# Top-32 attention: where GpSimd joins the masked scores of two units

## The edit

In an odd unit GpSimd now waits for the four masks of head 0 alone (`masked` at 8u + 4), runs its four joining additions back to back, then waits for the masks of head 1 (8u + 8) and runs the four additions of head 1. Before, it waited for all eight masks and ran joining and head additions in turns. Even units are as before, and no operation is added or taken away. The repeated wait on 8u + 4 inside the loop is already met after its first time.

```diff
                 for u in range(UNITS - 1):
 
+                    if u % 2:
+                        for c in range(4):
+                            pool.wait_ge(masked, 8 * u + 4)
+                            sa = slot(u, 0)[:, quarter(c)]
+                            nc.gpsimd.tensor_tensor(sa, sa, slot(u - 1, 0)[:, quarter(c)], ALU.add).then_inc(joined, 1)
                     pool.wait_ge(masked, 8 * u + 8)
                     for c in range(4):
                         sa = slot(u, 0)[:, quarter(c)]
                         if u % 2:
-                            nc.gpsimd.tensor_tensor(sa, sa, slot(u - 1, 0)[:, quarter(c)], ALU.add).then_inc(joined, 1)
                             pool.wait_ge(joined, 4 * (u // 2) + c + 1)
                         nc.gpsimd.tensor_tensor(sa, sa, slot(u, 1)[:, quarter(c)], ALU.add).then_inc(added, 1)
```

## The program it belongs to

```python
s = einsum("bqhd,bkhd->bhqk", x @ Wq, ctx @ Wk) * 32 ** -0.5     # (4, 4, 256, 4096)
least = top_k(s, 32)[0][..., -1:]                                # the 32nd score of a row
p = where(s >= least, exp(s - max), 0) / den                     # den: sum over the 32 kept
c = p.mean(heads) @ ctx                                          # (4, 256, 192)
```

## Baseline

| what | before |
|---|---|
| median of three runs | 3194.37 us |
| the profiled execution's own time | 3180.09 us |
| its span | 3178.2 us |
| granted TensorE clock, mean over the span | 0.862 |
| busy over the span: PE, DVE, ACT, POOL | 2501.1, 1600.1, 1040.1, 848.9 us |
| busy from 60 to 600 us: PE, DVE, ACT, POOL | 378.71, 474.21, 307.48, 206.68 us |

### One profiled run, no edit

The page is one execution under the profiler, slowest core; times in us unless marked ns, Lnnn a source line. Parts: engine busy times, 40 slices in busy tenths (PEclk is TensorE's granted clock), DMA queues, the critical chain, the costliest instruction groups (busy, mean ns, idle before and its releaser), DMA issues. The chain is left out here.

```text
span 3178.2 us, 60262 instructions
## 1 busy us (share of the span) xinstructions
PE 2501.1 (79%) x24642; PEld 1689.3 (53%) x24642; DVE 1600.1 (50%) x3452; ACT 1040.1 (33%) x1271; POOL 848.9 (27%) x477
## 2 busy tenths in 40 slices
PE   5687786440577585978999999999998589998588
PEld 3444353410524363346766676677675347777366
DVE  4988989648431444015445444444551445544442
ACT  4465655302202121113344334333432023333111
POOL 0433345100000000002666566566565100000000
PEclk9677677665588797989999999999999689999689
DMA  3020101000000101030010010010000200000342
GB/s 108 15 66 31 50 31 40 3 19 10 14 7 27 42 2 30 0 75 1 2 41 1 2 41 1 2 26 16 1 2 1 81 1 3 3 3 3 161 188 104
DMA packets 63445, 99.68 MB, mean 31 GB/s; under 512 B 8199, under 2 KB 48923, under 8 KB 58829
## 3 DMA queue, kind: packets, MB, share of 16 engines
q1 hardware_dynamic: 62988, 95.77, 9.7%
q0 software_dynamic: 192, 0.13, 0.0%
HBM read 94.76 MB, written 1.05 MB: 30 GB/s over the span
## 5 line engine op out<-in xcount | busy, mean ns | idle before, releaser
L1806 POOL TENSOR_TENSOR ctx_total<-ctx_total,ctx_pT 128x1024 f32<-128x1024 f32 x240 | 565.0, 2354 | 351.5 <-ACT ctx_pT L2003 349.7
L1969 DVE TENSOR_REDUCE ctx_tops<-ctx_sc 128x1 f32<-128x512 f32 x512 | 329.3, 686 | 274.9 <-PE ctx_sc L1894 270.5
L2003 ACT ACTIVATE ctx_pT<-ctx_work 128x1024 f32<-128x1024 f32 x256 | 262.2, 1024 | 542.3 <-PE ctx_work L1853 536.4
L1825 PE MATMUL ctx_acc<-ctx_pT,ctx_v 128*64 128x256 f32 x2048 | 278.2, 392 | 1.2 <-DVE ctx_o_all L1957 1.1
L1853 PE MATMUL ctx_work<-ctx_qT,ctx_kT 64*128 64x256 f32 x2048 | 263.0, 376 | 0.0
L482 DVE MAX8 topk_cand<-topk_s 128x8 f32<-128x128 f32 x1024 | 226.3, 278 | 22.1 <-ACT topk_s L666 21.6
L1853 PEld LDWEIGHTS ctx_work<-ctx_qT,ctx_kT 64*128 64x128 f32 x2048 | 196.2, 188 | 33.9
L1881 PEld LDWEIGHTS ctx_proj<-ctx_wv,ctx_ctxR 64*128 64x128 f32 x3072 | 191.1, 189 | 19.6 <-DVE ctx_v L1981 13.1
L1881 PE MATMUL ctx_proj<-ctx_wv,ctx_ctxR 64*128 64x128 f32 x3072 | 195.5, 274 | 7.0 <-DVE ctx_v L1981 4.8
L1867 PE MATMUL ctx_proj<-ctx_ctxR,ctx_wk 64*128 64x256 f32 x1536 | 192.1, 384 | 4.0 <-ACT ctx_kTb L2009 3.1
L352 POOL TENSOR_TENSOR topk_s<-topk_s 128x1024 f32<-128x1024 f32 x60 | 141.7, 2378 | 190.4 <-DVE topk_s L570 188.2
(11 more groups left out here) (611 smaller groups left out, 4211.3 us busy)
## 6 DMA issues: line engine op xcount, KB each, us to landing
moe_w<-in_moe_w_dram SPq DMA_DIRECT2D x32, 1024.0 KB, 7.7
topk_ctxc<-in_ctxT_dram SPq DMA_DIRECT2D x64, 192.0 KB, 3.0
topk_ctx<-in_ctx_dram SPq DMA_DIRECT2D x4, 3072.0 KB, 13.8
ctx_ctxR<-in_ctxT_dram SPq DMA_DIRECT2D x64, 192.0 KB, 3.8
mlp_w<-in_L_xattn_W_dram SPq DMA_DIRECT2D x2, 1024.0 KB
branches_vw<-in_lat_ws_dram SPq DMA_DIRECT2D x1, 1536.0 KB, 6.9
branches_v<-in_lat_ww_dram SPq DMA_DIRECT2D x1, 1536.0 KB, 15.2
keep_x<-in_x_dram SPq DMA_DIRECT2D x1, 1024.0 KB, 5.3
```

What stands on the lines that cost most here:

```text
L1806: ins = nc.gpsimd.tensor_tensor(sums, sums, p, ALU.add)
L1825: ins = nc.tensor.matmul(acc[H2[e], 0:T], v[:, slot, g, e * CD:(e + 1) * CD], pT[:, s % PS, e, j, :], start=(g == 0), stop=(g == KT_N - 1))
L1969: nc.vector.tensor_reduce(tops[:, k, w // TPB:w // TPB + 1], sc[:, (2 * w + e) % 3, :], X, ALU.max).then_inc(max_free, 1)
L2003: nc.scalar.activation(pT[:, s % PS].rearrange("p e j t -> p e (j t)"), work[:], ACT.Exp).then_inc(p_ready, 1)
```

## A guess before measuring

VectorE was taken to bound the top-32 attention. Stretched masks less absorbed waits left 2 to 5 us per pair, some 3 us, times 7 about 21 us lost: 3215 us, range 3188 to 3238 us.

## On the chip

The edit cost 1.1% of the run time.

| what | before | after |
|---|---|---|
| median | 3194.26 us (3192.32 to 3195.24, 4 runs) | 3227.56 us (3219.70 to 3233.12, 4 runs) |
| ratio, with its 95% interval | | 1.0107 [1.0083, 1.0130] |
| span of the profiled execution | 3178.2 us | 3221.3 us |
| start of the first unit's masks | 74.50 us | 81.06 us |
| from there to the start of the last unit's masks | 524.56 us | 561.97 us |

What follows compares the result with a forecast made beforehand.

Steps and rivals of the forecast that it cites:

- VectorE bounds the top-32 attention: Top-32 attention, 60 to 600 us: VectorE busy 474 of 540 us, its only large wait 40.2 us for ScalarE's exponentials.
- a mask beside a join would take 2.5 to 3.5 us: Head 1's masks in odd units: a VectorE mask of 1.2 us takes 2.5 to 3.5 us beside a GpSimd join.
- head 1's masks would end 5 to 9 us later: Odd units: head 1's masks, stretched beside joins, end 5 to 9 us later.
- the first sum would come some 4 us later: GpSimd in odd units: the added sums come some 4 us later when masks are stretched.
- VectorE's waits for exponentials absorb 2 to 3 us of that per pair: VectorE's waits for ScalarE's exponentials take up 2 to 3 us of the delay per pair of units.
- 2 to 5 us per pair are left, some 3 us: Net loss per pair of units after the waits: 2 to 5 us, some 3 us, about 21 us over 7.
- an undisturbed head start of the joins would give 0.6 us per pair: Joins started early on an undisturbed GpSimd: gain of 0.6 us per pair of units, 4 us in all.
- The rival cause: Odd units, posed for the experiments: first added quarter behind four joins costs the time; order alone about 3225 to 3245 us; no chance given.

## Afterwards

### Why the prediction held, and where a term was off

The main cause of the measured slowdown, 33.3 us, is that VectorE's masks and GpSimd's joins, set side by side by the change, almost take turns instead of running together. (A mask is one of VectorE's eight instructions per unit; a join is GpSimd's addition of the even unit's sum to head 0 of the odd one.) A mask beside a join took up to 3378 ns where it took 1280 ns alone, a join 3321 ns in the median where it took 2354 ns. VectorE bounds this stretch, and its masks grew there by 42.4 us in all.

Step by step:

- That VectorE bounds the top-32 attention, with exponentials as its only large wait: held. Its next wait, behind the branch ahead of the masks, is 14.7 us in all, before and after. Between the first unit's masks and the last unit's, 42.4 us more of masks less 4.9 us of waits is the 37.4 us by which the stretch grew.
- That a mask beside a join would take 2.5 to 3.5 us, argued from a copy of VectorE which went from 0.69 to 1.96 us beside an addition: held, with 3.36 to 3.38 us for 19 of the 21 stretched masks. The Trainium skill, SBUF — State Buffer, section "SBUF: two separate sides", has the pair of ports that both engines share as an exclusive lock: whichever instruction starts first keeps it to its end, if VectorE's has two SBUF inputs and GpSimd's reads SBUF. The trace agrees but for a remainder: alone, head 1's four masks take some 4.8 us and four joins some 9.3 us, 14.1 us one after the other and 9.3 us wholly side by side, and in odd unit 5 they took 13.3 us from the start of head 1's first mask to the end of the last join.
- That head 1's masks would end 5 to 9 us later in an odd unit: held, with 6.3 us (15.91 us for eight masks in place of 9.65 us), in part by luck: the 5 to 9 us are four masks at 1.3 to 2.3 us each, and it was three masks at 2.1 us each, as the first had begun before the joins. That the first sum would come some 4 us later: it was ready 5.8 us later, from 9.7 to 15.6 us behind the end of head 0's masks in odd unit 1.
- That VectorE's waits for exponentials absorb 2 to 3 us of that per pair: this is the term that missed, and no row had stood behind it. They fell from 40.2 to 35.3 us, 0.7 us per pair. A part of them could not shrink: in every even unit ScalarE does other work between the two halves of head 1's exponentials, and VectorE waits up to 2.2 us for the second half however late it comes; these are 14.4 of the 40.2 us before and 14.9 of the 35.3 us after. Why the rest fell only from 25.8 to 20.4 us is not shown. It is not that the sums were held up as much as the masks: with two joins early the first sum was ready only 1.7 us later behind head 0's masks, while head 1's masks ended 4.2 us later, and the waits still did not fall (40.4 us).
- That 2 to 5 us per pair are left, some 3 us: the terms do not give this. 5 to 9 us less 2 to 3 us are 2 to 7 us, and with the measured 6.3 us they are 3.3 to 4.3 us, 23 to 30 us in all. With the measured 0.7 us the sum is 7 x (6.1 - 0.7) us, about 38 us, with the 42.4 us of masks as 6.1 us per odd unit. So the slip and the term together put the forecast, 3215 us, below the 3227.56 us that were measured; the range to 3238 us held them.
- That an undisturbed head start of the joins would give 0.6 us per pair: not shown, and the prediction gives no working for it. No run had joins beside masks without some stretching.

What the runs say of the cause. With only two of the four joins early, the first sum came earlier behind the masks than before the change, and the kernel took 3214.09 us against 3190.46 us of the kernel before in the same session, its masks 27.2 us more and the stretch 28.3 us more. With each join replaced by two copies, at the same place, the masks grew by 15.3 us, the stretch by 14.4 us, and the kernel took 3201.62 us, though the first sum came 7.4 us behind the masks where it came 4.9 us behind them before. So over three kernels of early joins the loss follows the masks' growth (15.3, 27.2, 42.4 us) with 14.4, 28.3, 37.4 us of the stretch and 11.2, 23.6, 33.3 us of the whole time.

The rival cause, that the new order alone costs the time because the first added quarter comes behind four joins, was half right. With the joins ahead of the head additions but all of it behind the masks, no mask was stretched, and the kernel still took 3208.87 us, as the first added quarter was transposed 11.8 us behind the masks, 8.0 us before, and VectorE waited 18.1 us more for exponentials. The order has a price of its own, which the changed kernel does not pay, as it starts the joins early: in the same unit its first quarter was transposed 4.6 us behind the masks.

One more kernel was to add the meeting alone: the kernel before with 14 additions of 128 elements beside head 1's masks. It took 3219.26 us, but its masks grew by only 3.2 us, and VectorE waited 19.9 us more, as the additions ran on and held the joins up. It shows the price of late joins and not that of stretched masks.

What stays open: a kernel with the change's order and start and masks of 1.28 us was not run, nor one that lengthens VectorE's work there while GpSimd's stays as it was. Whether the head start alone would gain anything is therefore unknown. The later start of the first unit's masks in the trace after (81.06 against 74.50 us) goes with a granted clock of TensorE of 0.50 against 0.71 before any odd unit. Among the four other changed kernels it is 74.0 us at a clock of 0.67 in one and 81.4 to 82.4 us at 0.50 in three. What sets it is open.

### What to carry to other kernels

Before work of GpSimd is moved beside work of the engine that bounds a stretch, look at what both read from SBUF: an addition of two SBUF tensors beside a VectorE instruction with two SBUF inputs costs the bound engine nearly the whole addition (here 2.1 us of an addition of 2.35 us, and 6.3 us per odd unit for 4.8 us of head start). A gap in which GpSimd idles beside VectorE is only free if VectorE's instructions there leave GpSimd's reads alone, as the maxima (one input; in the trace before 278 ns in the mean beside an addition and 278 ns without one) do in this kernel. And idle time of the bound engine is not as such room for a delay: look at what ends each wait. Here 14.4 of the 40.2 us lay between two instructions of ScalarE whose distance is the same however late VectorE comes.

### What was not expected of the hardware

A copy on GpSimd, with one input, stretches VectorE's masks as well: masks up to 2060 ns, copies 1.94 us beside a mask against 1.03 us behind them. Additions of 128 elements hardly do: the longest mask beside them took 1505 ns, while they themselves took up to 1492 ns where their median is 399 ns, about as much as a mask of 1.28 us holds them up. So in these three kernels what a mask loses, 2.1, 0.8 and 0.1 to 0.2 us, goes with the length of the single GpSimd instruction it meets, 2.35, 1.04 and 0.40 us.
